# First attention of a fused vision and text block: where the projections of queries and keys stand among the steps

## The chip, the core and the metric

The program runs on one core of one Trainium2 chip. The metric is the time of one execution on the device in microseconds (us), less is better. Five engines work side by side, each through its own list of instructions in order: TensorE (PE, matmuls into PSUM banks; its weight loads are listed as PEld), VectorE (DVE), ScalarE (ACT), GpSimd (POOL, which here also issues DMAs) and SyncE (SP, DMAs only). They wait for one another on semaphores.

## The reference, cut to what matters

The model builds 16 sequences of 288 rows by 256 features (256 rows from an image, 32 from text), then runs attention, a latent attention with experts, a distance attention and a second set of experts. The change lies in the first attention alone:

```
def _L0_attn_ref(x, Wq, bq, Wk, bk, Wv, bv, Wo, bo):       # x: layer norm of h
    q = _split_heads(x @ Wq + bq, h)                        # 16 heads of 64
    k = _split_heads(x @ Wk + bk, h)
    v = _split_heads(x @ Wv + bv, h)
    pattern = jnp.einsum('bhid,bhjd->bhij', k, q) * scale
    prob = jax.nn.softmax(pattern, axis=-2)
    out = jnp.einsum('bhis,bhid->bhsd', prob, v)
    ...
    return concat @ Wo + bo
h = h + _L0_attn_ref(_layernorm(h, axis=-1), ...)
```

## The kernel before

`stage_attention` loops over the 16 sequences (`pe.Fori(0, B)` and the same on the other engines). One turn of the loop has 16 steps, hd = 2 to 17, one head each; since the work is a pipeline, a step holds work of several heads. Every fp32 value of the projections, the probabilities and the values is kept as two parts, high and low, so that a product is three matmuls (`matmul3`, lines 124 to 126): ACT writes the high part (`split_high`, line 115), DVE the low one (line 119, and line 1078 for queries and keys, where a bias is added).

In step hd, each engine does the following, in this order:

- **PE**: scores of head hd+1 (line 404, six matmuls), product of probabilities and values of head hd-2 (`pe_values`, `attn_p_o`), then the step's *extra*, then it transposes the probabilities of head hd (`pe_turn`, line 417, nine transposes into `attn_p_t`). `pe_turn` waits until DVE has made the low part of the head before (`copied2`), because there is one `attn_p_t`. After it come the *late* parts: the output projection (line 1036) in every fourth step.
- **ACT**: high part of the transposed probabilities of head hd-1 (line 115), scaling of head hd (line 471), exponentials of head hd+1 (line 446), then the extra.
- **DVE**: maxima of the scores of head hd+1 (line 490), low part of the transposed head hd-1 (line 119, `attn_prob_t`), every other step the bias of the output (line 507), the inverse of the sums (line 496), then the extra, then late parts: the sum into `h` (line 1123), the next sequence's norm (lines 717 to 729, steps 6 and 8).
- **POOL**: a third of the scaling (line 477), and the four DMAs (line 898) that copy a pair's keys from `k_of_pair` to `k_t`.

The extras come from dictionaries. With the four steps of a group called A (hd = 2, 6, 10, 14), B, C and D: A and C project the queries and the keys of one pair of heads, B the values of four heads in two pieces, and D has no extra but the output projection as a late part. Step 11 (a B) also transposes the next sequence's normed rows (`x_t`, line 973). A pair's queries and keys are projected three steps before its first scores.

Projections, scores, the output and `x_t` share five PSUM banks (`ring`), given out in the order of the list `order`; a use may start when the use five places earlier has been read (`Ring.claim`), whatever it was: scores are read when their exponential is done, queries and keys when their low part is done.

Of the kernel before, what the change touches and what calls it, by code (L numbers as in the profile page):

```python
# [30 lines left out]
S = IMG + TXT  # L31
# [4 lines left out]
KD = D // 128  # L36
# [22 lines left out]
def wait(eng, tally, b, n):  # L59

    if isinstance(b, int) and b * tally.per + tally.ahead + n <= 0:
        return
    eng.wait_ge(tally.sem, tally.now(b, n))
# [704 lines left out]
def stage_attention(nc, A, keep, sem, sb, pb):  # L768
# [31 lines left out]

    LEAD = 2
    steps = range(LEAD, NH + LEAD)
    qk_at = {hd: (hd + 4) // 2 for hd in steps if hd % 2 == 0}
    v_at = {hd: (hd + 1) // 4 for hd in steps if hd % 4 == 3}
    X_AT = NH - 5
    out_at = {hd: (hd - 5) // 4 for hd in steps if hd % 4 == 1}
# [1 line left out]
    order = []  # L808
    for hd in steps:
        order += [("s", hd + 1, j) for j in range(NJ)]  # L810
        order += [("q", qk_at[hd]), ("k", qk_at[hd])] if hd in qk_at else []
        order += [("v", v_at[hd], i) for i in range(2)] if hd in v_at else []
        order += [("x", k) for k in range(KD)] if hd == X_AT else []
        order += [("o", out_at[hd], i) for i in range(2)] if hd in out_at else []

    def at_use(*what):


        return order.index(what)
# [14 lines left out]
    while len(freed) % len(banks):  # L834
        freed.append(freed[-len(banks)])
    ring = Ring(banks, freed)
    qk_full, v_full = Tally(sem("qk_full"), 2 * KE), Tally(sem("v_full"), 2 * KV)

    out_done = Tally(sem("out_done"), 2 * KV)
    halves = (slice(0, 2), slice(2, NJ))  # L840
# [20 lines left out]
    with nc.Block() as block:  # L861
# [20 lines left out]
        @block.gpsimd  # L882
        def _(pool):
            pool.memset(minus_half[:, :], -0.5).then_inc(consts, 1)
            pool.memset(zero[:, :, :], 0.0).then_inc(zero_done, 1)
            pool.memset(ones[:, :], 1.0).then_inc(consts, 1)
            pool.memset(h[:, NT:NT + NJ], 0.0).then_inc(consts, 1)
            pool.memset(eps[:, :], LN_EPS).then_inc(consts, 1)
            pool.wait_ge(consts, 4)
            norm.pool_inverse(pool, eps, minus_half, at_first)  # L890

            def stack_keys(m):
                def stack(pool, b):
                    wait(pool, k_low, b, m + 1)
                    pool.sem_inc(k_seen, 1)
                    for i in range(2):
                        for half in range(2):
                            pool.dma_start(k_t[HD * half:HD * half + HD, m % 2, i], k_of_pair[HD * i:HD * i + HD, m % 2])\  # L898
                                .then_inc(k_stacked[m % 2].sem, 16)
                return stack  # L900

            late = {hd: stack_keys(m) for hd, m in qk_at.items()}
            stack_keys(KE)(pool, -1)
            stack_keys(KE + 1)(pool, -1)
            heads.pool_scale(pool, -1, NH)
            heads.pool_steps(pool, -1, late)
            late[6] = join(late[6], lambda pool, b: norm.pool_inverse(pool, eps, minus_half, at_turn(b)))
            with pool.Fori(0, B) as b:
                heads.pool_steps(pool, b, late)
            for i in range(2):  # L910
                pool.wait_ge(k_stacked[i].sem, 64 * (KE // 2 * B + 2 - i))

        @block.scalar
        def _(act):
            for i, (name, w, k, scale) in enumerate(raws):
                act.wait_ge(raw_in[i % 2], 16 * (i // 2 + 1))
                act.activation(w[:, 0, k], raw[:, i % 2], ACT.Copy, scale=scale).then_inc(raw_high, 1)
            act.wait_ge(w_in, 16 * 5)
            act.activation(bq[:, :], bq[:, :], ACT.Copy, scale=HD ** -0.5).then_inc(bq_done, 1)
            act.wait_ge(bq_done, 1)  # L920
            act.wait_ge(zero_done, 1)
            xs = keep["xs"].rearrange("(n p) d -> n p d", p=128)
            for i in range(0, xs.shape[0], 5):
                act.dma_start(xs[i:i + 5].rearrange("n p d -> p n d"), zero[:, :, :].to_broadcast([128, 5, D])).then_inc(xs_zeroed, 16)
            act.wait_ge(v_zeroed, 4)

            def x_parts(at):
                for k in range(KD):
                    act.wait_ge(turned_x.sem, at(turned_x, k + 1))
                    split_high(act, x_t[:, 0, k], ring.bank(at_use("x", k))[:, 0:S]).then_inc(x_high.sem, 1)  # L930

            def qk_parts(m):
                def parts(act, b):
                    wait(act, qk_full, b, 2 * m + 1)
                    for i in range(2):
                        r = slice(HD * i, HD * i + HD)
                        ins = act.activation(q_t[r, m % 2, i], ring.bank(at_use("q", m))[r, 0:S], ACT.Identity, bias=bq[r, m % KE:m % KE + 1])
                    ins.then_inc(q_high.sem, 1)
                    wait(act, qk_full, b, 2 * m + 2)
                    act.activation(k_of_pair[:, m % 2, 0], ring.bank(at_use("k", m))[:, 0:S], ACT.Identity, bias=bk[:, m % KE:m % KE + 1])\  # L940
                       .then_inc(k_high.sem, 1)
                return parts

            def v_parts(g):
                def parts(act, b):
                    for i in range(2):
                        wait(act, v_full, b, 2 * g + i + 1)
                        split_high(act, v_to(g, 0, i), full_v(g, i)).then_inc(v_high.sem, 1)
                return parts

            x_parts(at_first)
            qk_parts(KE)(act, -1)
            qk_parts(KE + 1)(act, -1)
            heads.act_exps(act, -1, NH)
            v_parts(KV)(act, -1)
            extra = {hd: qk_parts(m) for hd, m in qk_at.items()} | {hd: v_parts(g) for hd, g in v_at.items()}
            heads.act_steps(act, -1, extra)
            extra[X_AT] = join(extra[X_AT], lambda act, b: x_parts(at_turn(b)))
            with act.Fori(0, B) as b:
                heads.act_steps(act, b, extra)  # L960
            act.wait_ge(xs_zeroed, 16 * (xs.shape[0] // 5))

        @block.tensor
        def _(pe):
# [9 lines left out]
                                          ident[0:TR, 0:TR])  # L974
                    mm.then_inc(turned_x.sem, 1)

            def project_qk(m):
                def both(pe, b):
                    if m == KE:
                        wait(pe, x_low, b, KD)  # L980
                    for n, w in (("q", wq), ("k", wk)):
                        u = at_use(n, m)
                        ring.claim(pe, b, u)
                        for k in range(KD):
                            mm = matmul3(pe, ring.bank(u)[:, 0:S], parts(w, k, slice(128 * (m % KE), 128 * (m % KE) + 128)), parts(x_t, k),
                                         k == 0, k == KD - 1)
                        mm.then_inc(qk_full.sem, 1)
                return both

            def project_v(g):  # L990
                def values(pe, b):
# [51 lines left out]
            keys = lambda hd, part: k_t[:, hd // 2 % 2, hd % 2, part]  # L1043

            for m in range(KE, KE + 2):
                project_qk(m)(pe, -1)
                wait(pe, q_low, -1, m + 1)
                wait(pe, k_low, -1, m + 1)
            heads.pe_scores(pe, -1, NH, ring.claim, q(-1), keys)
            project_v(KV)(pe, -1)  # L1050
            extra = {hd: project_qk(m) for hd, m in qk_at.items()} | {hd: project_v(g) for hd, g in v_at.items()}
            heads.pe_steps(pe, -1, ring.claim, q(-1), keys, values(-1), ident, extra)

            wait(pe, heads.exp_done, -1, NJ * (NH + LEAD + 1))
# [8 lines left out]
        def _(dve):  # L1063
# [13 lines left out]
            def biased_low(to, full, bias, high):  # L1077
                return dve.scalar_tensor_tensor(out=to, in0=full, scalar=bias, in1=high.bitcast(F32), op0=ALU.add, op1=ALU.subtract)  # L1078

            def qk_parts(m):  # L1080
                def parts(dve, b):
                    wait(dve, q_high, b, m + 1)
                    for i in range(2):
                        r = slice(HD * i, HD * i + HD)
                        other = slice(HD * (1 - i), HD * (1 - i) + HD)
                        ins = biased_low(q_t[other, m % 2, i], ring.bank(at_use("q", m))[r, 0:S], bq[r, m % KE:m % KE + 1], q_t[r, m % 2, i])
                    ins.then_inc(q_low.sem, 1)
                    wait(dve, k_high, b, m + 1)
                    biased_low(k_of_pair[:, m % 2, 1], ring.bank(at_use("k", m))[:, 0:S], bk[:, m % KE:m % KE + 1], k_of_pair[:, m % 2, 0])\
                        .then_inc(k_low.sem, 1)  # L1090
                return parts
# [33 lines left out]

            next_tile = lambda b: lambda j: h[:, slot(b + 1, j)]
            out = lambda m: (o_t[:, m % 4], bv[:, m % KE:m % KE + 1])
            qk_parts(KE)(dve, -1)
            qk_parts(KE + 1)(dve, -1)
            heads.dve_first(dve)  # L1130
            v_parts(KV)(dve, -1)
            extra = {hd: qk_parts(m) for hd, m in qk_at.items()} | {hd: v_parts(g) for hd, g in v_at.items()}
            heads.dve_steps(dve, -1, out, extra)
            extra[X_AT] = join(extra[X_AT], lambda dve, b: x_parts(at_turn(b)))
            late = {hd: add(g) for hd, g in out_at.items()}
# [1736 lines left out]
```

## Time and profile before

| what | value |
|---|---|
| median of 3 runs | 4595.92 us (4595.81 to 4612.32) |
| the profiled execution's own time | 4605.2 us |
| its span, first to last instruction | 4603.5 us |
| loop of the first attention, from the first transpose of its first turn to the last | 237.09 to 1714.50 us |
| mean granted clock of TensorE over the span | 0.906 of full speed |

The profile is of one execution. Its own time is 1.7 us above its span and 9.3 us above the median of the runs. A start in the rows is counted from the span's start. A number in brackets at a row's end is how long the engine sat idle before it, and what released it. Matmul ends overlap the next start, so the length of a run of matmuls is read from start to start.

### The profile page before, as it was taken

How to read it: one execution, taken by the hardware profiler on the slowest of the kernel's cores; microseconds unless marked ns; L12 is line 12 of the kernel's file. 1: busy time of each engine (PE TensorE's matmuls, PEld its weight loads, DVE VectorE, ACT ScalarE, POOL GpSimd, SP SyncE). 2: the span in 40 equal slices, each digit the busy share in tenths (PEclk: the TensorE clock that was granted, in tenths of full speed). 3: DMA queues.
4: the chain of work that ended last, by engine and by line, in shares of the span. 5: the costliest groups of instructions: out<-in, count | busy, mean ns of one | idle time of the engine just before them, and what ended most of it. 6: DMA issues, size and time to landing. Idle time of an engine off the chain costs nothing. (4 is left out here: it accounts for less than half of the span.)

```text
span 4603.5 us, 85521 instructions
## 1 busy us (share of the span) xinstructions
PE 3650.2 (79%) x26274; PEld 3232.0 (70%) x26274; DVE 2785.4 (61%) x6520; ACT 2253.3 (49%) x5774; POOL 1245.9 (27%) x1630
## 2 busy tenths in 40 slices
PE   0198999999998987999999970898666129999989
PEld 0188888888888875777777750897444019899989
DVE  8366666666666665666666650565444765466656
ACT  0177776777677763555555530564222003344433
POOL 0033333333333330111111117222555016000034
PEclk9999999999999997999999985999777559999999
DMA  3722222222222220000000002554100001233333
GB/s 84 228 56 48 49 51 50 52 51 50 47 51 51 51 61 4 0 0 0 0 0 0 0 6 76 185 195 136 31 27 24 0 25 55 65 122 117 117 95 93
DMA packets 166608, 271.35 MB, mean 59 GB/s; under 512 B 28451, under 2 KB 101700, under 8 KB 165522
## 3 DMA queue, kind: packets, MB, share of 16 engines
q0 software_dynamic: 77088, 168.92, 14.0%
q1 hardware_dynamic: 74450, 88.04, 6.3%
q10 hardware_dynamic: 15008, 13.65, 0.9%
q8 instruction: 28, 0.46, 0.0%
q14 instruction: 34, 0.28, 0.0%
HBM read 124.04 MB, written 65.80 MB: 41 GB/s over the span
## 5 line engine op out<-in xcount | busy, mean ns | idle before, releaser
L446 ACT ACTIVATE attn_prob<-ring,attn_neg_max 96x288 f32<-96x288 f32 x777 | 375.6, 490 | 237.1 <-DVE attn_neg_max L490 237.1
L618 ACT ACTIVATE lat_prob<-lring,lat_neg_max 96x96 f32<-96x96 f32 (+2 forms) x795 | 275.9, 414 | 377.9 <-DVE lat_neg_max L651 377.9
L477 POOL TENSOR_SCALAR attn_prob<-attn_prob,attn_inv_sum 96x288 f32<-96x288 f32 x259 | 258.8, 999 | 692.0 <-DVE attn_inv_sum L496 683.2
L898 POOL DMA_DIRECT2D k_t<-k_of_pair x524 | 275.2, 536 | 320.1 <-DVE k_of_pair L1078 301.0
L417 PE MATMUL attn_p_t<-ident,attn_prob 96*96 96x96 f32 x2322 | 247.5, 254 | 140.0 <-DVE attn_prob_t L119 140.0
L651 DVE TENSOR_REDUCE lat_neg_max<-lring 96x1 f32<-96x96 f32 (+2 forms) x795 | 234.8, 346 | 170.5 <-PE lring L574 166.6
L417 PEld LDWEIGHTS attn_p_t<-ident,attn_prob 96*96 96x96 f32 x2322 | 214.9, 130 | 159.4 <-issue 158.5
L490 DVE TENSOR_REDUCE attn_neg_max<-ring 96x1 f32<-96x288 f32 x777 | 305.5, 444 | 10.5 <-PE ring L404 4.8
L591 PE MATMUL lat_p_o<-lat_prob_t,lv 96*32 96x288 f32 (+2 forms) x1578 | 305.8, 330 | 0.0
L115 ACT ACTIVATE attn_prob_t<-attn_p_t 96x864 fp32r<-96x864 f32 x257 | 227.6, 885 | 122.3 <-PE attn_p_t L417 120.8
L404 PE MATMUL ring<-k_t,q_t 128*96 128x288 f32 x1554 | 276.1, 313 | 3.0 <-DMA k_t<-k_of_pair 2.2
L119 DVE TENSOR_TENSOR attn_prob_t<-attn_p_t,attn_prob_t 96x864 fp32r<-96x864 f32 x257 | 268.0, 1043 | 0.0
L573 PE MATMUL lring<-lk_t,lq_t 128*96 128x96 f32 (+2 forms) x1590 | 264.7, 291 | 3.2 <-ACT t_t L1314 2.5
L1881 ACT ACTIVATE ex_act<-ex_p_g 128x384 f32<-128x384 f32 (+1 forms) x256 | 123.5, 482 | 273.6 <-PE ex_p_u L126 189.2
L2075 POOL DMA_INDIRECT xs<-rows,slots x192 | 179.2, 933 | 270.6 <-issue 251.6
L471 ACT ACTIVATE attn_prob<-attn_prob,attn_inv_sum 96x288 f32<-96x288 f32 x516 | 245.1, 524 | 0.0
L591 PEld LDWEIGHTS lat_p_o<-lat_prob_t,lv 96*32 96x32 f32 x1578 | 151.9, 109 | 131.1
L1036 PE MATMUL ring<-wo,o_t 128*96 128x256 f32 x768 | 238.1, 466 | 0.0
L1123 DVE TENSOR_TENSOR h<-ring,h 96x512 f32 (+1 forms) x128 | 70.9, 554 | 272.8 <-PE ring L1036 179.7
L124 PE MATMUL attn_p_o<-attn_prob_t,v 96*128 96x288 f32 x768 | 229.1, 298 | 0.0
L125 PE MATMUL attn_p_o<-attn_prob_t,v 96*128 96x288 f32 x768 | 228.8, 298 | 0.0
L126 PE MATMUL attn_p_o<-attn_prob_t,v 96*128 96x288 f32 x768 | 228.6, 298 | 0.0
(421 smaller groups left out, 11720.0 us busy)
## 6 DMA issues: line engine op xcount, KB each, us to landing
k_t<-k_of_pair POOLq DMA_DIRECT2D x524, 144.0 KB, 2.9
ex_raw<-in_L_ffn_ew POOLq DMA_DIRECT2D x48, 512.0 KB, 4.5
xs<-zero_rows ACTq DMA_DIRECT2D x20, 640.0 KB, 8.7
ex_x<-xs SPq DMA_DIRECT2D x32, 384.0 KB, 5.8
ys<-ex_y SPq DMA_DIRECT2D x32, 384.0 KB, 2.6
ex_x<-xs SPq DMA_DIRECT2D x32, 360.0 KB
ys<-ex_y SPq DMA_DIRECT2D x32, 360.0 KB, 4.8
sh_x<-rows SPq DMA_DIRECT2D x32, 288.0 KB, 3.8
```

Of the source, the lines that this page charges most:

```text
L119: return dve.tensor_tensor(to, src, high.bitcast(F32), ALU.subtract)
L404: mm = pe.matmul(self.scores(hd, j), q(hd, j), k(hd, part), start=part == 0, stop=part == 1)
L417: mm = pe.transpose(self.p_t[:, at:at + TR], self.prob[:, hd % 2, j, TR * kt:TR * kt + TR], ident[0:TR, 0:TR])
L446: act.activation(self.prob[:, hd % 2, j], self.scores(hd, j), ACT.Exp, bias=self.neg_max[:, hd % 2, j:j + 1], accum_out=self.row_sum[:, hd ...
L471: act.activation(p, p, ACT.Copy, scale=self.inv_sum[:, hd % 2, j:j + 1]).then_inc(self.scaled.sem, 1)
L477: pool.tensor_scalar(p, p, self.inv_sum[:, hd % 2, 2:3], None, ALU.mult).then_inc(self.scaled2.sem, 1)
L490: dve.tensor_reduce(self.neg_max[:, hd % 2, j:j + 1], self.scores(hd, j), AX.X, ALU.max, negate=True).then_inc(self.max_done.sem, 1)
L573: pe.matmul(to, q(hd, j), k(hd, part, TR * (j + 1)), start=part == 0, stop=False)
L591: mm = pe.matmul(self.p_o[g % 2][at:at + self.hw, TR * kt:S], v(hd, kt), self.prob_t[:, hd % 2, self.col[kt]:self.col[kt] + S - TR * kt], ...
L618: act.activation(self.prob[:, hd % 2, self.row[j]:self.row[j] + TR * (j + 1)], self.place(hd, j), ACT.Exp, bias=self.neg_max[:, hd % 2, j: ...
L898: pool.dma_start(k_t[HD * half:HD * half + HD, m % 2, i], k_of_pair[HD * i:HD * i + HD, m % 2])\
L1036: mm = pe.matmul(to, o_t[:, m % 4, TR * j:TR * j + TR], wo[:, m], start=m % 2 == 0, stop=m % 2 == 1 and m != KE - 1)
```

## The change

Keys stay in the even steps (A and C), three steps before their use. Queries go to the odd steps (B and D), two steps before their use. So A and C project keys alone, B queries and values, D queries, and D's output projection stays where it was. The semaphore that told of both projections becomes two, the functions for both are cut in two, and `order`, which gives out the banks, follows the new places. Before the loop each pair's keys now come ahead of its queries. Nothing is added or left out.

```
-    qk_at = {hd: (hd + 4) // 2 for hd in steps if hd % 2 == 0}
+    k_at = {hd: (hd + 4) // 2 for hd in steps if hd % 2 == 0}
+    q_at = {hd: (hd + 3) // 2 for hd in steps if hd % 2}
...
         order += [("s", hd + 1, j) for j in range(NJ)]
-        order += [("q", qk_at[hd]), ("k", qk_at[hd])] if hd in qk_at else []
+        order += [("k", k_at[hd])] if hd in k_at else []
+        order += [("q", q_at[hd])] if hd in q_at else []
         order += [("v", v_at[hd], i) for i in range(2)] if hd in v_at else []
...
-    qk_full, v_full = Tally(sem("qk_full"), 2 * KE), Tally(sem("v_full"), 2 * KV)
+    q_full, k_full, v_full = Tally(sem("q_full"), KE), Tally(sem("k_full"), KE), Tally(sem("v_full"), 2 * KV)
+
+    def all_extra(k_parts, q_parts, v_parts):
+
+        extra = {hd: k_parts(m) for hd, m in k_at.items()} | {hd: q_parts(m) for hd, m in q_at.items()}
+        for hd, g in v_at.items():
+            extra[hd] = join(extra[hd], v_parts(g))
+        return extra
...
-            late = {hd: stack_keys(m) for hd, m in qk_at.items()}
+            late = {hd: stack_keys(m) for hd, m in k_at.items()}
...
-            extra = {hd: project_qk(m) for hd, m in qk_at.items()} | {hd: project_v(g) for hd, g in v_at.items()}
+            extra = all_extra(project_k, project_q, project_v)
```

On ACT (`k_parts`, `q_parts`) and DVE the same cut is made with the same instructions.

On PE, the last step of the loop (hd = 17, a D): before, the transposes (L417) follow the values' product (`attn_p_o`) directly.

```order
L124 MATMUL attn_p_o<-attn_prob_t,v 128x288
L125 MATMUL attn_p_o<-attn_prob_t,v 128x288
L126 MATMUL attn_p_o<-attn_prob_t,v 128x288
L63 REGISTER_ALU
L417 MATMUL attn_p_t<-ident,attn_prob 96x96 x3
```

The same place in the changed kernel:

```order
L126 MATMUL attn_p_o<-attn_prob_t,v 128x288
L63 REGISTER_ALU
L124 MATMUL ring<-x_t,wq 128x288
L125 MATMUL ring<-x_t,wq 128x288
L126 MATMUL ring<-x_t,wq 128x288
L124 MATMUL ring<-x_t,wq 128x288
L125 MATMUL ring<-x_t,wq 128x288
L126 MATMUL ring<-x_t,wq 128x288
L63 REGISTER_ALU
L417 MATMUL attn_p_t<-ident,attn_prob 96x96 x3
```

Six matmuls of the queries' projection (`wq`) now stand between the product and the transposes; they have left step C.

On DVE, the end of step hd = 8 (a C, the one that also norms the next sequence's rows, L729), before the maxima of step D, as a difference:

```order
 L496 RECIPROCAL attn_inv_sum<-attn_row_sum 96x3
 L63 REGISTER_ALU
-L1078 SCALAR_TENSOR_TENSOR q_t<-ring,bq,q_t 64x288 x2
-L1078 SCALAR_TENSOR_TENSOR k_of_pair<-ring,bk,k_of_pair 128x288
+L1095 SCALAR_TENSOR_TENSOR k_of_pair<-ring,bk,k_of_pair 128x288
 L727 REGISTER_ALU
 L729 TENSOR_SCALAR xn<-h,ln_mv,ln_inv 96x256 x3
```

The queries' low part (two instructions) has left the end of step C; the keys' stays.

On DVE, the end of step hd = 7 (a B), before the maxima of step C, as a difference:

```order
 L63 REGISTER_ALU
 L496 RECIPROCAL attn_inv_sum<-attn_row_sum 96x3
+L1095 SCALAR_TENSOR_TENSOR q_t<-ring,bq,q_t 64x288 x2
 L119 TENSOR_TENSOR v<-ring,v 96x8x64
 L119 TENSOR_TENSOR v<-ring,v 96x4x64
```

The queries' low part now stands ahead of the values' low parts in step B.

## Rows read from the trace of the kernel before

**Rows 1.** The page's head: the whole execution.
```profile
span 4603.5 us, 85521 instructions
```
**Rows 2.** Whom PE waited for in the loop, 237.09 to 1714.50 us: us, times, longest.
```profile
PE attn_p_t L417 <- DVE attn_prob_t L119: 136.5, 80, 2.7
```
**Rows 3.** Timeline of PE, steps A to D of one group.
```profile
957.96 0.29 PE L124 MATMUL attn_p_o<-attn_prob_t,v 96*128 96x288 f32 x1
...
963.48 0.28 PE L124 MATMUL ring<-wv,x_t 128*96 128x256 f32 x1
...
965.61 0.91 PE L417 MATMUL attn_p_t<-ident,attn_prob 96*96 96x96 f32 x9
...
967.15 0.30 PE L124 MATMUL attn_p_o<-attn_prob_t,v 96*128 96x288 f32 x1
...
968.34 0.30 PE L124 MATMUL ring<-x_t,wq 128*128 128x288 f32 x1
...
969.14 0.29 PE L124 MATMUL ring<-x_t,wk 128*128 128x288 f32 x1
...
969.95 0.91 PE L417 MATMUL attn_p_t<-ident,attn_prob 96*96 96x96 f32 x9
970.63 1.01 PE L404 MATMUL ring<-k_t,q_t 128*96 128x288 f32 x6
971.48 0.30 PE L124 MATMUL attn_p_o<-attn_prob_t,v 96*128 96x288 f32 x1
...
974.55 0.94 PE L417 MATMUL attn_p_t<-ident,attn_prob 96*96 96x96 f32 x9 [1.72 <-DVE attn_prob_t L119]
```
**Rows 4.** Timeline of DVE, the same group.
```profile
958.79 1.04 DVE L119 TENSOR_TENSOR attn_prob_t<-attn_p_t,attn_prob_t 96x864 fp32r<-96x864 f32 x1
...
965.73 1.02 DVE L119 TENSOR_TENSOR v<-ring,v 96x512 fp32r<-96x512 f32 x2 [0.38 <-ACT v L115]
...
967.93 1.04 DVE L119 TENSOR_TENSOR attn_prob_t<-attn_p_t,attn_prob_t 96x864 fp32r<-96x864 f32 x1
...
970.66 1.05 DVE L1078 SCALAR_TENSOR_TENSOR q_t<-ring,bq,q_t 64x288 fp32r<-64x288 f32 x2 [0.57 <-ACT q_t L937]
971.74 0.52 DVE L1078 SCALAR_TENSOR_TENSOR k_of_pair<-ring,bk,k_of_pair 128x288 fp32r<-128x288 f32 x1
972.18 1.17 DVE L490 TENSOR_REDUCE attn_neg_max<-ring 96x1 f32<-96x288 f32 x3
973.27 1.04 DVE L119 TENSOR_TENSOR attn_prob_t<-attn_p_t,attn_prob_t 96x864 fp32r<-96x864 f32 x1
```
**Rows 5.** Timeline of ACT, steps B and C of the same group.
```profile
964.66 0.20 ACT L446 ACTIVATION_READ_ACCUMULATOR attn_prob<-ring,attn_neg_max 96x1 f32 x1
...
969.63 1.00 ACT L937 ACTIVATE q_t<-ring,bq 64x288 fp32r<-64x288 f32 x2
970.66 0.50 ACT L940 ACTIVATE k_of_pair<-ring,bk 128x288 fp32r<-128x288 f32 x1
```
**Rows 6.** Timeline of PE, transposes of steps 7 (B) and 9 (D) of one turn.
```profile
1010.65 0.94 PE L417 MATMUL attn_p_t<-ident,attn_prob 96*96 96x96 f32 x9 [0.75 <-DVE attn_prob_t L119]
...
1020.59 1.18 PE L417 MATMUL attn_p_t<-ident,attn_prob 96*96 96x96 f32 x9 [2.66 <-DVE attn_prob_t L119]
```
**Rows 7.** Timeline of DVE, end of step 11.
```profile
1035.13 0.81 DVE L119 TENSOR_TENSOR x_t<-ring,x_t 128x288 fp32r<-128x288 f32 x2
```
In the last group a row is: stretch, its length, busy us (instructions) of PE, PEld, DVE, ACT and POOL, then the granted clock of TensorE as a share of full speed, the DMA share and GB/s.

**Rows 8.** Windows behind the waits of steps 7 and 9, of two turns, of the loop.
```profile
1010.65:1020.59 9.94, 7.28 (x61) 7.04 (x61) 8.31 (x20) 8.14 (x23) 4.29 (x7) 1.00 0.21 46
...
1021.15:1024.56 3.41, 3.41 (x13) 2.38 (x12) 0.00 (x0) 1.74 (x3) 0.92 (x1) 0.50 0.17 44
...
237.09:328.48 91.39, 82.79 (x614) 75.84 (x612) 62.49 (x139) 66.82 (x179) 33.61 (x50) 0.96 0.23 53
328.48:424.17 95.69, 87.18 (x614) 78.45 (x612) 62.50 (x139) 67.23 (x179) 34.17 (x51) 0.91 0.22 49
...
237.09:1714.50 1477.41, 1340.14 (x9741) 1221.37 (x9738) 996.35 (x2216) 1066.14 (x2838) 540.01 (x798) 0.94 0.22 51
```

More of the change, by code:

```diff
@@ L930, in x_parts, with q_parts @@
                     split_high(act, x_t[:, 0, k], ring.bank(at_use("x", k))[:, 0:S]).then_inc(x_high.sem, 1)
-            def qk_parts(m):
+            def q_parts(m):
                 def parts(act, b):
-                    wait(act, qk_full, b, 2 * m + 1)
+                    wait(act, q_full, b, m + 1)
                     for i in range(2):
@@ L938, in parts, with k_parts @@
                     ins.then_inc(q_high.sem, 1)
-                    wait(act, qk_full, b, 2 * m + 2)
+                return parts
+            def k_parts(m):
+                def parts(act, b):
+                    wait(act, k_full, b, m + 1)
                     act.activation(k_of_pair[:, m % 2, 0], ring.bank(at_use("k", m))[:, 0:S], ACT.Identity, bias=bk[:, m % KE:m % KE + 1])\
@@ L951, in _ @@
             x_parts(at_first)
-            qk_parts(KE)(act, -1)
-            qk_parts(KE + 1)(act, -1)
+            for m in range(KE, KE + 2):
+                k_parts(m)(act, -1)
+                q_parts(m)(act, -1)
             heads.act_exps(act, -1, NH)
             v_parts(KV)(act, -1)
-            extra = {hd: qk_parts(m) for hd, m in qk_at.items()} | {hd: v_parts(g) for hd, g in v_at.items()}
+            extra = all_extra(k_parts, q_parts, v_parts)
             heads.act_steps(act, -1, extra)
@@ L975, in turn_x, with project, pair @@
                     mm.then_inc(turned_x.sem, 1)
-            def project_qk(m):
-                def both(pe, b):
+            def project(n, w, full, m):
+                def pair(pe, b):
                     if m == KE:
                         wait(pe, x_low, b, KD)
[L981 to L988, printed above, removed]
+                    u = at_use(n, m)
+                    ring.claim(pe, b, u)
+                    for k in range(KD):
+                        mm = matmul3(pe, ring.bank(u)[:, 0:S], parts(w, k, slice(128 * (m % KE), 128 * (m % KE) + 128)), parts(x_t, k),
+                                     k == 0, k == KD - 1)
+                    mm.then_inc(full.sem, 1)
+                return pair
+            project_k = lambda m: project("k", wk, k_full, m)
+            project_q = lambda m: project("q", wq, q_full, m)
             def project_v(g):
@@ L1045, in _ @@
             for m in range(KE, KE + 2):
-                project_qk(m)(pe, -1)
+                project_k(m)(pe, -1)
+                project_q(m)(pe, -1)
                 wait(pe, q_low, -1, m + 1)
@@ L1078, in biased_low, with q_parts @@
                 return dve.scalar_tensor_tensor(out=to, in0=full, scalar=bias, in1=high.bitcast(F32), op0=ALU.add, op1=ALU.subtract)
-            def qk_parts(m):
+            def q_parts(m):
                 def parts(dve, b):
@@ L1087, in parts, with k_parts @@
                     ins.then_inc(q_low.sem, 1)
+                return parts
+            def k_parts(m):
+                def parts(dve, b):
                     wait(dve, k_high, b, m + 1)
@@ L1127, in _ @@
             out = lambda m: (o_t[:, m % 4], bv[:, m % KE:m % KE + 1])
-            qk_parts(KE)(dve, -1)
-            qk_parts(KE + 1)(dve, -1)
+            for m in range(KE, KE + 2):
+                k_parts(m)(dve, -1)
+                q_parts(m)(dve, -1)
             heads.dve_first(dve)
             v_parts(KV)(dve, -1)
-            extra = {hd: qk_parts(m) for hd, m in qk_at.items()} | {hd: v_parts(g) for hd, g in v_at.items()}
+            extra = all_extra(k_parts, q_parts, v_parts)
             heads.dve_steps(dve, -1, out, extra)
```

## The prediction, made before the changed kernel ran

> **What bounds the kernel now.** I started from the page's head, which gives the span [rows 1], and asked whom PE waits for while the first attention loops, since PE is the busiest engine there. One kind of wait is left: the transposes wait for DVE's low part of the head before, 80 times, 136.5 us in all [rows 2], five waits a turn over 16 turns. The timeline of a group shows where. In steps A, B and C the transposes follow the projection with no idle time. In step D they stand 1.72 us late [rows 3]: PE has only scores (970.63 to 971.48, 0.85) and values (1.19, read from 967.15 to 968.34), while DVE still works off step C's extra. There DVE's queries (1.05) and keys (0.52), the maxima (1.17) and the low part (1.04) stand in one row without a gap from 970.66 to 974.31 [rows 4]; PE starts 0.24 later, at 974.55. So the wait in D is the price of C's extra, on DVE, and of D's having no extra, on PE. In the norm's group D waits 2.66 and B 0.75 [rows 6]. The other three groups are like the plain one.
>
> The waits have a second price. Behind step 9's wait the granted clock is 0.50, that is 1.2 GHz in place of 2.4 [rows 8], and PE's matmuls there, mostly the output projection, take twice as long. Two turns of the same instructions show what that costs: one takes 91.39 us at a mean clock of 0.96, another 95.69 at 0.91 [rows 8]. Time at the low level is twice the missing share: 7.3 and 17.2 us. So 4.30 us more for 9.9 us of low clock, 0.43 us for each. The loop's mean is 0.94 over 1477.41 us [rows 8]: 177 us at the low level, and 177 x 0.43 = 77 us lost. Behind step 7's 0.75 us the clock stays at 1.00 until the next wait [rows 8].
>
> **The change, part by part.** No instruction is added or removed, so PE's sum of work is the same. What counts is each step's balance between PE's run and DVE's, and both move.
>
> *Step D.* PE gets the queries' six matmuls ahead of its transposes: 0.80 of cover (968.34 to 969.14) [rows 3]. DVE loses the queries' low part from the end of C, 1.05 [rows 4], and ACT the high part of 1.00 ahead of the keys' [rows 5]; the keys' matmuls still end where C's transposes begin, so the keys' parts can follow them at once. Together 1.85 us against a wait of 1.72: it goes. I take 0.10 as what is left, for hand-overs.
>
> *Step C.* The other side. PE loses 0.80 of cover. Before, DVE's low part ended at 967.93 + 1.04 = 968.97; with 0.24 PE could have started at 969.21 and came at 969.95, so there were 0.74 of slack [rows 3, 4]. That alone leaves a wait of 0.06. Step B also ends with one thing more on ACT and DVE: the queries' parts ahead of the values'. In B the transposes move back by the queries' 0.80. ACT's exponentials ended at 964.86, 0.75 ahead of the transposes at 965.61 [rows 3, 5], hence 1.55 ahead of them then; the queries' high part (1.00) ends 0.55 ahead, their low part (1.05) 0.50 behind, the values' low part (1.02) 1.52 behind. Before it ended at 966.75, 1.14 behind [rows 4]. So DVE may leave B up to 0.38 later, which is also the idle time it now has there. The wait in C is between 0.06 and 0.44; I take the middle, 0.25.
>
> *Step A.* PE keeps scores, values and keys. Values start at 957.96, so without the queries PE is ready at 957.96 + 1.19 + 0.80 = 959.95. DVE's low part ends at 958.79 + 1.04 = 959.83 [rows 3, 4]; with 0.24 that is 960.07. Wait: about 0.13. The output projection and its sum on DVE, which stand in front of it, don't move.
>
> *Step B* gets 0.80 more on PE ahead of its transposes, more than the 0.75 it ever waited [rows 6]: no wait.
>
> A plain group then waits 0.13 + 0.25 + 0.10 = 0.48, say 0.5, in place of 1.72. In the norm's group D waited 2.66 - 1.72 = 0.94 longer than in a plain one; I leave that, 1.44. In the group with `x_t`, DVE has 0.81 more at the end of B [rows 7], and PE its transposes; between 0 and 0.81, I take 0.4 more for C, 0.9. A turn: 2 x 0.5 + 1.44 + 0.9 = 3.3 us, over 16 turns 53. Before it was 136.5 [rows 2]. **Saved in waits: 83 us.** The bounds: twice that left (30 saved), or 1.5 a turn left (112 saved).
>
> *The clock.* What is left is in pieces of 0.1 to 1.0 us. Behind 0.75 the clock stayed up, and behind 2.66 it fell [rows 8]. I take it to stay up in the whole loop: **77 us**. The bounds: 0, or half of the low time, 89.
>
> The Trainium skill speaks against this last term. Its page "TensorE: Matmul & The Clock Gate", section "A second HAM failure mode: psum-queue depth-cycling", says that in a kernel that goes round PSUM banks, frequent short idles between groups of matmuls are enough to make the clock go back and forth. By that rule the 77 us stay lost. This trace agrees with it for the long waits only.
>
> *Costed at nothing.* The banks: a use waits for what stood five places earlier. In B the second piece of the values now takes the bank of the same step's first scores, so it waits for their exponential. Before, all three exponentials of B ended at 964.86, and the second piece begins after two thirds of the values' run of 2.13, at 964.90 [rows 3, 5]; with the queries ahead it begins 0.80 later, so some 0.8 is spare even for the last. In A the last scores take the bank of D's queries, whose low part has the time of the output projection to end. The keys' DMAs on POOL start with the keys' low part, which comes no later against its step than before, three steps ahead of use. Queries are needed two steps ahead, some 9 us; their chain of ACT and DVE takes 2. Work ahead of the loop changes order only.
>
> *Sum.* The profiled execution took 4605.2 us, 1.7 more than its span. 4605.2 - 83 - 77 = 4445. The median of the runs is 9.3 lower than that execution, so 4436 is my forecast for the median, 3.5% less.
>
> **The rivals.**
>
> *The clock falls all the same.* The short waits, or the transposes beside them, are enough. Then 4595.9 - 83 = 4513. For it: the page above, and that C and D now each wait shortly, 4 us apart. Against it: B's 0.75 and the transposes behind it, with the clock at 1.00 [rows 8].
>
> *The wait moves from D to C.* Step B has queries and values on ACT (1.00 and the values') and on DVE (1.05 and 1.02). If none of it fits into idle time, DVE leaves B 1.00 + 1.05 - 0.80 = 1.25 later against the transposes, and C waits 0.06 + 1.25 = 1.3. A plain group waits 1.5; a turn 2 x 1.5 + 2.4 + 1.9 = 7.3, 117 us of 136.5. With half of the clock's loss back, 4595.9 - 20 - 38 = 4538; with none of it, 4576. Against it: ACT's exponentials end 0.75 ahead of the transposes already, and DVE sat idle 0.38 ahead of the values' low part [rows 4, 5].
>
> *Slower: the values' second piece waits for its bank.* The new claim ties PE, ahead of its transposes, to an exponential of the same step. If that were w us late, PE would stop w in each B, 64 w in all; the gain is gone at 160 / 64 = 2.5 us. That needs the first exponential more than 4 us later than in the rows. At w = 3 the time is 4436 + 192 = 4628. Nothing in the profile speaks for it but the position in the list of banks.
>
> **How the numbers follow.** The forecast's case (waits down to 1.5 to 6 us a turn, clock up nearly everywhere) has 0.83; the clock's rival 0.07, the wait moved to C 0.07 (of which 0.04 ends below the mark), the bank's 0.03. What a measurement of this kernel can tell from no change is about 0.5%, 23 us. Faster by more than that: 0.83 + 0.07 + 0.03 = 0.93; within it 0.04; slower 0.03. The range: at the low end 1.5 us a turn left and 89 us from the clock, 4595.9 - 112 - 89 = 4395, taken as 4390; at the high end twice 3.3 left (30 saved) and 77 from the clock, 4489, taken as 4490. It leaves out about 0.17.
>
> **What would show it.** In the trace after: PE's wait for DVE's low part in the loop falls from 136.5 to some 50 us, spread over A, C and D, with none in B; D's plain wait is at most 0.3; the norm's group keeps the longest waits, about 1 us in D; the granted clock of the loop is near 1.00, and turns take about 82 us with little difference between them; DVE's and ACT's busy time is the same. The prediction is wrong if C's plain wait is over 1 us, if the values' second piece waits for an exponential, or if the clock falls behind waits of under 1 us.

## The result, and the profile after

The changed kernel takes 4433.45 us (median of 4 runs, 4431.82 to 4434.27), the kernel before 4595.86 (4 runs): a ratio of 0.9638, 95% interval 0.9616 to 0.9660. The forecast was 4436, between 4390 and 4490. The profiled span fell from 4603.5 [rows 1] to 4431.2 us, by 172.3. The loop of the first attention, 237.77 to 1546.88 us, accounts for 168.3 of it. The stages behind it are 4.7 us shorter and the part ahead of it is 0.7 longer, for reasons that no run here shows.

Whom PE waits for in that loop now (us, times, longest):

```profile
PE attn_p_t L417 <- DVE attn_prob_t L119: 23.9, 50, 0.9
PE attn_p_t L417 <- issue: 1.7, 10, 0.2
```

Of 136.5 us [rows 2] 25.6 are left (as listed; what a listed wait leaves out stands below). The windows, as in [rows 8]: two turns and the loop.

```profile
320.22:402.56 82.34, 80.44 (x614) 73.58 (x613) 63.38 (x139) 67.44 (x178) 33.74 (x50) 1.00 0.25 57
402.56:484.94 82.38, 80.47 (x615) 73.55 (x614) 63.38 (x139) 67.46 (x178) 33.75 (x50) 1.00 0.25 57
237.77:1546.88 1309.11, 1278.47 (x9745) 1170.56 (x9744) 1009.15 (x2214) 1074.50 (x2836) 537.57 (x798) 1.00 0.25 57
```

The granted clock is 1.00 in the whole loop, where it was 0.94 (the trace's record of the clock has no low stretch in it), and the turns, which took 91.4 to 95.7 us, now differ by hundredths. DVE and ACT are as busy as before (1009 us against 996, 1075 against 1066): nothing was made cheaper.

The timeline of PE shows a plain group's steps B, C and D, then the transposes of C and D in the norm's group (steps 8 and 9):

```profile
902.43 0.91 PE L417 MATMUL attn_p_t<-ident,attn_prob 96*96 96x96 f32 x9
903.12 1.01 PE L404 MATMUL ring<-k_t,q_t 128*96 128x288 f32 x6
...
905.16 0.30 PE L124 MATMUL ring<-x_t,wk 128*128 128x288 f32 x1
...
906.26 0.94 PE L417 MATMUL attn_p_t<-ident,attn_prob 96*96 96x96 f32 x9
906.99 1.02 PE L404 MATMUL ring<-k_t,q_t 128*96 128x288 f32 x6
...
909.05 0.30 PE L124 MATMUL ring<-x_t,wq 128*128 128x288 f32 x1
...
909.91 0.94 PE L417 MATMUL attn_p_t<-ident,attn_prob 96*96 96x96 f32 x9
910.69 2.76 PE L1052 MATMUL ring<-wo,o_t 128*96 128x256 f32 x12
...
926.03 0.94 PE L417 MATMUL attn_p_t<-ident,attn_prob 96*96 96x96 f32 x9 [0.30 <-DVE attn_prob_t L119]
930.62 0.94 PE L417 MATMUL attn_p_t<-ident,attn_prob 96*96 96x96 f32 x9 [0.83 <-DVE attn_prob_t L119]
```

In D the queries begin at 909.05, take 0.80, and the transposes follow at 909.91: the 1.72 us of [rows 3] are gone but for 0.06. In C the keys begin at 905.16, so PE is ready at 905.96 and starts at 906.26, 0.30 later. Gaps in brackets are counted from a modelled end of the matmul before, which reaches past the next start (one projection matmul is drawn 0.30 us long, and six take 0.80). So the short ones stand in no bracket and are read from starts like this, and each one in a bracket is 0.16 too short: in [rows 3] the values end at 971.48 + 1.19 = 972.67 and D's transposes start at 974.55, 1.88 us later, where 1.72 is listed. The output projection behind D now takes 2.4 us (910.69 to 913.10, where the next scores start).

DVE beside it, as in [rows 4]:

```profile
901.86 1.05 DVE L1095 SCALAR_TENSOR_TENSOR q_t<-ring,bq,q_t 64x288 fp32r<-64x288 f32 x2 [0.57 <-ACT q_t L946]
902.94 1.02 DVE L119 TENSOR_TENSOR v<-ring,v 96x512 fp32r<-96x512 f32 x2
903.88 1.17 DVE L490 TENSOR_REDUCE attn_neg_max<-ring 96x1 f32<-96x288 f32 x3
904.97 1.04 DVE L119 TENSOR_TENSOR attn_prob_t<-attn_p_t,attn_prob_t 96x864 fp32r<-96x864 f32 x1
906.87 0.17 DVE L496 RECIPROCAL attn_inv_sum<-attn_row_sum 96x3 f32<-96x3 f32 x1 [0.85 <-ACT attn_prob L446]
907.10 0.52 DVE L1095 SCALAR_TENSOR_TENSOR k_of_pair<-ring,bk,k_of_pair 128x288 fp32r<-128x288 f32 x1
907.53 1.17 DVE L490 TENSOR_REDUCE attn_neg_max<-ring 96x1 f32<-96x288 f32 x3
908.63 1.04 DVE L119 TENSOR_TENSOR attn_prob_t<-attn_p_t,attn_prob_t 96x864 fp32r<-96x864 f32 x1
```

At the end of C only the keys stand ahead of the maxima. At the end of B the queries' low part stands ahead of the values', which end at 903.96, 1.53 us behind the transposes of 902.43, where it was 1.14: that is C's wait.

### The profile page after: what moved, and what is told of

It reads as the page before. It is cut to its first block and busy times, and to the rows that moved or that the text cites. A ratio compares the mean times of both kernels' runs of the same rounds, so it can differ in the third digit from the quotient of the medians.

```text
span 4431.2 us, 85489 instructions
## 1 busy us (share of the span) xinstructions
PE 3587.9 (81%) x26274; PEld 3179.7 (72%) x26274; DVE 2800.0 (63%) x6520; ACT 2261.4 (51%) x5774; POOL 1244.0 (28%) x1630
## 5 line engine op out<-in xcount | busy, mean ns | idle before, releaser
L417 PE MATMUL attn_p_t<-ident,attn_prob 96*96 96x96 f32 x2322 | 240.4, 249 | 31.4 <-DVE attn_prob_t L119 25.8
L417 PEld LDWEIGHTS attn_p_t<-ident,attn_prob 96*96 96x96 f32 x2322 | 197.7, 126 | 68.1 <-issue 64.0
L119 DVE TENSOR_TENSOR ex_w<-ex_raw,ex_w 128x1024 fp32r<-128x1024 f32 x112 | 136.8, 1221 | 148.5 <-ACT ex_w L115 146.1
L404 PEld LDWEIGHTS ring<-k_t,q_t 128*96 128x96 f32 x1554 | 205.6, 163 | 20.0 <-issue 7.3
```

The costliest lines, as they stand in the source:

```text
L119: return dve.tensor_tensor(to, src, high.bitcast(F32), ALU.subtract)
L404: mm = pe.matmul(self.scores(hd, j), q(hd, j), k(hd, part), start=part == 0, stop=part == 1)
L417: mm = pe.transpose(self.p_t[:, at:at + TR], self.prob[:, hd % 2, j, TR * kt:TR * kt + TR], ident[0:TR, 0:TR])
```

## Experiments

My theory was that D's wait is the sum of PE's missing cover and DVE's extra work, and that the clock's loss follows from the long waits. Two others stood against it: that one of the two sides alone makes the gain, and that the clock's gain has another cause in the change. All ratios are to the kernel before, run on the same chip. The experiments ran on more than one chip, so differences of a few us between two of them are read from the loops of their traces.

**cover_only: PE's side alone.** The kernel before, with six matmuls more in each D that nobody reads. Nothing is left out.

```
+        order += [("d", out_at[hd])] if hd in out_at else []
         order += [("o", out_at[hd], i) for i in range(2)] if hd in out_at else []
...
+            extra |= {hd: unread(g) for hd, g in out_at.items()}     # claims a bank, six matmuls of wq and x_t
```

> The kernel before, with six more matmuls of the queries' shape in every step D, ahead of the transposes, into a bank of their own turn in the ring; nobody reads them. PE gets the cover, DVE and ACT keep step C's queries. My theory (cover and relief both count, and the clock follows the long waits): plain D waits 1.72 - 0.80 = 0.9 us, the norm's 1.9; PE's work grows by 0.80 in each of 64 steps, 51 us, and the waits fall by as much, so the loop gains only what the clock gives back, some three quarters of 65 us: 4545 us. If cover alone explains the change: plain D wait near 0. If the clock's loss has nothing to do with the wait's length: the granted clock stays 0.94 in the loop and the time at 4596.

Measured: 4536.37 us, ratio 0.9856 (0.9817 to 0.9894). The loop's waits and its window:

```profile
PE attn_p_t L417 <- DVE attn_prob_t L119: 83.5, 79, 1.9
PE ring L404 <- DVE h L1136: 7.7, 15, 0.5
...
234.58:1644.42 1409.84, 1317.76 (x10124) 1228.51 (x10122) 995.80 (x2216) 1063.65 (x2838) 540.14 (x798) 1.00 0.24 53
```

The waits fall by 53 us, what 64 x 0.80 of idle matmuls take. PE has that much more to do and waits that much less, and the loop is still 67.6 us shorter than 1477.41 [rows 8]. What is left, some 66 us, is the clock's, now at 1.00 after rounding. The trace's record of the clock says the same: 14 us of the loop are at the low level, in four stretches, where it was 167 in 35; 153 us less, at the 0.43 of the prediction, are 66. So cover alone is not the change's whole gain, and the clock's share is real: here nearly nothing else was gained.

**read_later and read_later_2: DVE's and ACT's side alone.** PE projects as before; C's queries are read by ACT and DVE in D.

```
+    q_at = {hd: (hd + 4) // 2 for hd in steps if hd % 2 == 0}
+    q_read_at = {hd: (hd + 4) // 2 for hd in steps if hd % 4 == 2} | {hd: (hd + 3) // 2 for hd in steps if hd % 4 == 1}
...
-            extra = all_extra(k_parts, q_parts, v_parts)
+            extra = all_extra(k_parts, q_parts, v_parts, q_read_at)
```

> The other half alone: PE projects queries and keys in A and C as before, but step C's queries are read by ACT and DVE in step D, behind D's exponentials and inverse; A is left as it was. DVE and ACT get the relief, PE gets no cover. My theory: plain D waits 1.72 - 1.05 = 0.7 us, the norm's 1.6, B's 0.75 stays: 64 x 1.05 = 67 us less waiting, and most of the clock's loss back (55): 4475 us. If cover alone explains the change: D still waits 1.7 and the time stays at 4596.

Measured: 4697.46 us, ratio 1.0209 (1.0169 to 1.0249): slower, which no theory had. Its waits of PE in the loop, and one D with the output projection behind it:

```profile
PE ring L1051 <- DVE q_t L1094: 91.5, 63, 1.7
PE attn_p_t L417 <- DVE attn_prob_t L119: 70.6, 79, 1.6
...
447.64 0.94 PE L417 MATMUL attn_p_t<-ident,attn_prob 96*96 96x96 f32 x9 [0.70 <-DVE attn_prob_t L119]
450.19 2.83 PE L1051 MATMUL ring<-wo,o_t 128*96 128x256 f32 x12 [1.60 <-DVE q_t L1094]
```

D's transposes wait 0.70, as worked out. But the edit made a wait of its own: five places back in the list of banks from the output projection stand C's queries, and now PE waits for their low part. The bank list was forgotten in the plan of the experiment, not in the change. So the run was made again with one unwritten place in the list:

```
+        order += [("d", q_read_at[hd])] if hd in out_at else []
         order += [("o", out_at[hd], i) for i in range(2)] if hd in out_at else []
...
-               "x": lambda k: (x_low, k + 1)}
+               "x": lambda k: (x_low, k + 1), "d": lambda m: (q_low, m + 1)}
```

> The run read_later again without the wait that it made: there the output projection's first piece claimed the bank of C's queries, which are now read only at the end of D. One place more in the list of banks in every D, which nothing is written to and which counts as free when those queries are read, gives the output projection C's keys' bank and the step's first scores' bank in place of it. My theory: plain D waits 0.7 us as in read_later, the norm's 1.6, B's 0.75; the output projection waits for nothing; the loop's waits fall from 136.5 to 16 x 4.5 = 72 us and the clock falls seldom, behind some of the norm's: about 4475 us. If the delayed reading itself holds up step A (its maxima stand behind D's queries on DVE), A's transposes wait instead and it stays above 4530.

Measured: 4484.94 us, ratio 0.9761 (0.9743 to 0.9778). Its waits:

```profile
PE attn_p_t L417 <- DVE attn_prob_t L119: 70.6, 79, 1.6
PE ring L404 <- DVE h L1144: 7.7, 15, 0.5
...
237.16:1591.50 1354.34, 1275.38 (x9740) 1184.57 (x9738) 1001.75 (x2214) 1077.01 (x2835) 540.43 (x798) 0.99 0.25 56
```

The relief alone takes 1.02 of D's 1.72 us, and the clock rises to 0.99. Neither side is the whole: relief leaves 0.70, cover leaves 0.90, both together leave 0.06. By starts, as that 0.06 is read, the wait was 1.88, relief leaves 0.86 and cover 1.06: 1.02 and 0.82 taken off, and 1.88 less both is 0.04. The two sides add up.

**half: only C's queries go to D.** A projects both as before, B values only.

```
+    q_at = {hd: (hd + 4) // 2 for hd in steps if hd % 4 == 2} | {hd: (hd + 3) // 2 for hd in steps if hd % 4 == 1}
```

> Only step C's queries go to D; A projects queries and keys as before, B only values. My theory: C's remaining wait in the changed kernel (0.1 to 0.3) comes from the queries that B carries, so here C waits at most 0.1; D as in the changed kernel (0.1, the norm's 0.9); B's wait in the norm's group comes back (0.75), A has none. A turn waits about 1.9 us, as in the changed kernel: 4433 us, within 8. If C's wait comes from the cover of 0.80 that C itself lost, it stays at 0.2 to 0.3 and the time is 4440 or more.

Measured: 4426.47 us, ratio 0.9623 (0.9609 to 0.9636), the loop 1300.85 us against 1309.11. Transposes of B, C and D in the norm's group, and the loop:

```profile
590.39 0.94 PE L417 MATMUL attn_p_t<-ident,attn_prob 96*96 96x96 f32 x9 [0.72 <-DVE attn_prob_t L119]
594.03 0.94 PE L417 MATMUL attn_p_t<-ident,attn_prob 96*96 96x96 f32 x9
598.87 0.94 PE L417 MATMUL attn_p_t<-ident,attn_prob 96*96 96x96 f32 x9 [1.08 <-DVE attn_prob_t L119]
...
237.87:1538.72 1300.85, 1269.87 (x9740) 1170.65 (x9738) 1001.98 (x2214) 1070.23 (x2835) 537.48 (x798) 1.00 0.26 58
```

C has no listed wait in any turn, though it lost the same 0.80 of cover; by starts it waits 0.06 to 0.13. So the listed wait in C of the changed kernel needs the queries that B carries. The queries of A bring nothing by their move; those of C bring all of it.

**keys_odd: the mirror.** Queries in even steps, keys in odd ones.

```
-    k_at = {hd: (hd + 4) // 2 for hd in steps if hd % 2 == 0}
-    q_at = {hd: (hd + 3) // 2 for hd in steps if hd % 2}
+    k_at = {hd: (hd + 3) // 2 for hd in steps if hd % 2}
+    q_at = {hd: (hd + 4) // 2 for hd in steps if hd % 2 == 0}
```

> The mirror: queries in the even steps (three ahead of use), keys in the odd ones (two ahead). PE's cover in D is the same 0.80, DVE's relief at the end of C only 0.52 (the keys' low part) in place of 1.05. My theory: plain D waits about 1.72 - 0.80 - 0.52 = 0.4, the norm's 1.3, C nearly nothing, B nothing: some 3 us a turn in place of 1.8, clock up, 4452 us. If which of the two is moved makes no difference: 4433. If the keys' DMAs can't land in two steps, the scores wait for k_t and it is slower than that.

Measured: 4526.78 us, ratio 0.9835 (0.9797 to 0.9874): 75 us above my figure. The waits of PE, one of them on PE's timeline, and POOL's issue of the keys that it waits for:

```profile
PE ring L404 <- DMA k_t<-k_of_pair: 45.8, 43, 4.3
PE attn_p_t L417 <- DVE attn_prob_t L119: 30.5, 62, 1.2
...
422.62 1.00 PE L404 MATMUL ring<-k_t,q_t 128*96 128x288 f32 x6 [0.80 <-DMA k_t<-k_of_pair]
...
417.84 2.10 POOL L907 DMA_DIRECT2D k_t<-k_of_pair  x4
```

The third case of the expectation holds: two steps are often too short for keys, in 43 of the 128 pairs by the listed waits. POOL ends its four issues at 419.94 and the scores start 2.7 us later, 0.80 after they could. Queries need no DMA, so they are the ones that can move.

**delay_1 and delay_2: the wait put back into the changed kernel.** One DVE instruction that nobody reads, at the end of every C, over 800 and 1600 numbers a partition.

```
+            def unread(dve, b):
+                dve.tensor_tensor(raw[:, 0:2, 0:800], raw[:, 0:2, 0:800], raw[:, 0:2, 0:800], ALU.max)   # 0:1 in delay_1
```

> The changed kernel with one DVE instruction of about 1.0 us (a maximum over 800 numbers that nobody reads) at the end of every step C, so that D's transposes wait again: about 1.0 us in the plain groups and 1.9 in the norm's. The wait itself costs 64 x 1.0 = 64 us: 4497 us if the clock never falls. My theory: the clock stays up behind waits of 1.0 and falls behind some of the norm's 1.9, which costs up to 16 x 2 = 30 more: 4497 to 4530. If the clock falls behind every wait of about 1 us that stands ahead of the output projection: 4560.

> As delay_1, with one DVE instruction of about 1.9 us: plain D waits 1.9 to 2.0 us and the norm's 2.8, a little more than in the kernel before. The waits cost 64 x 1.9 = 122 us: 4555 if the clock stays up. My theory: the clock falls behind these waits as it did before, for some 60 to 75 us more: 4615 to 4630. If the clock's loss before came from something else that the change removed (the place of the queries' matmuls), it stays up here: 4555.

Measured: 4500.17 (ratio 0.9787, 0.9744 to 0.9830) and 4623.92 us (1.0049, 1.0034 to 1.0065). The loops' waits, of delay_1 and then of delay_2:

```profile
PE attn_p_t L417 <- DVE attn_prob_t L119: 78.0, 98, 1.7
```
```profile
PE attn_p_t L417 <- DVE attn_prob_t L119: 129.9, 99, 2.6
```

A turn of delay_1, then two turns of delay_2 with unlike clocks:

```profile
323.27:409.18 85.91, 80.59 (x615) 73.51 (x614) 66.75 (x143) 67.67 (x178) 33.73 (x50) 1.00 0.24 55
```
```profile
328.28:425.29 97.01, 88.38 (x615) 77.98 (x614) 70.14 (x143) 67.88 (x178) 34.87 (x51) 0.91 0.22 49
425.29:516.18 90.89, 82.26 (x615) 74.72 (x612) 70.11 (x143) 67.82 (x178) 32.85 (x49) 0.98 0.23 52
```

With the queries in their new places and long waits in D, the low clock is back, at the price found before: 6.12 us for 17.5 - 3.6 = 13.9 us of low clock, 0.44 us for each. So the place of the matmuls is not what raised the clock; the long waits' absence is. With 0.7 to 1.0 us in three D of four, delay_1 costs 67 us more than the changed kernel, of which 54 are listed waits (78.0 - 23.9). Its clock has six low stretches in the loop, some 20 us, all behind the norm's D, which waits 1.7 us there.

**norm_in_d and half_norm: the last long wait.** The next sequence's norm moves on DVE into the steps D, ahead of the inverse, where DVE is idle; half_norm does that on top of half.

```
-            late[6] = lambda dve, b: norm.dve_stats(...)
-            late[8] = lambda dve, b: norm.dve_apply(...)
+            early[5] = lambda dve, b: norm.dve_stats(...)
+            early[9] = lambda dve, b: norm.dve_apply(...)
...
+            if hd in (early or {}):
+                early[hd](dve, b)
             self.dve_inverse(dve, b, hd + 1)
```

> The changed kernel with the next sequence's norm on DVE moved: the statistics from the end of step 6 into step 5, the normed rows from the end of step 8 into step 9, both ahead of the inverse, where DVE sits idle 0.5 us for the exponentials and 0.6 for the queries' high part. My theory: the 0.88 us that D waits in the norm's group is the price of the normed rows at the end of C; it goes, with 0.1 in A and 0.1 in C: 16 x 1.1 = 17 us less, 4416. If the later inverse holds up the scaling or the queries, A or D waits instead and the time stays at 4433.

> Both: only step C's queries go to D, and the norm stands in D's idle time. My theory: B's 0.75 and D's 0.9 in the norm's group go, C waits at most 0.1: under 0.5 us a turn in place of 1.8, some 22 us less than the changed kernel, 4411. If the idle time in D is not real: 4433 or more.

Measured: 4414.86 us (0.9589, 0.9576 to 0.9602) and 4397.71 us (0.9568, 0.9550 to 0.9587). The waits of PE in the loop of norm_in_d, then of half_norm with its window:

```profile
PE attn_p_t L417 <- DVE attn_prob_t L119: 5.1, 17, 0.3
```
```profile
PE attn_p_t L417 <- POOL attn_prob L477: 0.8, 1, 0.8
...
236.15:1505.92 1269.77, 1266.49 (x9740) 1170.89 (x9738) 1001.57 (x2214) 1070.42 (x2835) 537.04 (x798) 1.00 0.26 59
```

The normed rows were the price of step 9's wait, as thought. half_norm beats both kernels, by 4.3% and, by the ratios, by 0.7%: its PE is busy 1266.49 of 1269.77 us. Waits of some 15 us are still in it by starts, 0.04 to 0.2 in each C and D, which a busy PE hides. It came out 13 us below its expectation: by starts the waits fell from 53 us in the changed kernel to 15, and only 25 of these 38 us are listed.

## Why the prediction was right

*The bound.* The loop was held up by D's transposes and by the clock behind them, and both were given back. half_norm gives the loop almost without either, 1269.77 us. The loop before was 1477.41 [rows 8]; of the 207.6 between them 136.5 are listed waits, and some 71 are left over for the clock.

*Step D.* Predicted 0.10 left, measured 0.06. read_later_2 and cover_only show both terms at their size: relief 1.02 of the 1.05, cover 0.82 of the 0.80 (0.90 left).

*Step C.* Predicted between 0.06 and 0.44, taken 0.25; in the plain group above 0.30. The upper bound's chain was exact in its middle (the values' low part 1.53 behind the transposes, worked out as 1.52), but before the change DVE had waited a little for C's scores too, so less of it reached C's transposes.

*The norm's group.* Predicted 0.94 above a plain one; D's listed wait there is 0.83 to 0.90, by starts 1.04, some 0.97 above a plain one.

*Steps A and B.* The output projection and its sum in front of A did not move; A's wait of 0.13 is nowhere listed; by starts it is nothing in the turn's first group, 0.13 in the last, 0.18 in that with `x_t`, and twice the forecast in the norm's, where the keys begin at 915.28, take 0.80, and the transposes come 0.25 later:

```profile
915.28 0.30 PE L124 MATMUL ring<-x_t,wk 128*128 128x288 f32 x1
...
916.33 0.94 PE L417 MATMUL attn_p_t<-ident,attn_prob 96*96 96x96 f32 x9
```

B's 0.75 is gone, as the queries' cover said, and half, which has no queries in B, has it again.

*The sizes.* The 53 us left were for the most part worked out from starts, and by starts 53 are left: in each step, from the end of the run of matmuls in front (its last start and one spacing) to the first transpose, added over the 256 steps. Listed are 25.6, because each listed wait is 0.16 short and the shortest are not listed. By group it came out less well: a turn has 0.40 and 0.52 in the plain groups (forecast 0.5 each), 1.74 in the norm's (1.44), 0.70 in that with `x_t` (0.9). That these add up to the forecast's 3.3 is in part luck.

What was mis-sized is the other end. 136.5 is a sum of listed waits, and by starts the same 80 waits took 149, so the saving was 96 and not 83: the prediction set a listed sum against one read from starts. The clock's term of 77 was some 5 too large. 0.94 is 0.943 after rounding; by the trace's record of the clock 167 us of the loop were at the low level and not 177, and at 0.43 that is 72. 96 and 72 make the 168 of the loop.

The total is closer than its terms, by luck. From one profiled execution to the other, 4605.2 to 4432.8, 172 us were saved, 12 more than the 160 forecast: 13 too few in the waits, 5 too many in the clock, 4 outside the loop. The forecast then took off 9.3 for the median, but the changed kernel's profiled execution lies 0.7 below its median, so there was nothing to take off. The kernel before ran, among the experiments, 4591.2 us at a granted clock of 0.909 and 4618.4 at 0.904; so the 9.3 was probably clock loss too, which the 77 had already counted. The two errors, 12 and 10, nearly cancel, and 4436 lies 3 from 4433.

*The rivals.* The clock did not fall behind the changed kernel's short waits: the loop's clock is 1.00. The Trainium skill's rule of frequent short idles ("TensorE: Matmul & The Clock Gate", "A second HAM failure mode: psum-queue depth-cycling") does not show at this kernel's short waits, nor at those of 0.9 us in cover_only; delay_2's waits bring the clock's swings back. In cover_only all four low stretches stand at the norm's D, which waits 1.85. But waits under 1 us are not harmless everywhere. read_later_2's loop has ten low stretches; five stand behind the norm's D (1.61), and the other five behind the last D of a turn, where PE waited 0.70 for the transposes and 0.51 for the next scores:

```profile
311.60 0.94 PE L417 MATMUL attn_p_t<-ident,attn_prob 96*96 96x96 f32 x9 [0.70 <-DVE attn_prob_t L119]
...
317.79 1.40 PE L404 MATMUL ring<-k_t,q_t 128*96 128x288 f32 x6 [0.51 <-DVE h L1144]
...
318.20:321.60 3.40, 3.40 (x16) 3.40 (x15) 2.38 (x5) 1.55 (x6) 0.67 (x1) 0.50 0.00 0
```

So this rival was nearer than the prediction's one observation against it (step 7's 0.75) made it look. Whether one of these two waits or both together bring the clock down was not tested.

The wait did not move to C as a whole, since DVE's and ACT's idle time in B took most of it. The values' second piece never waited for its bank: no such wait is listed. The same kind of wait is what made read_later slower, at another place of the list.

## What to carry to other kernels

Where one engine waits for another in every fourth step, look at both sides of that step: the work that the waiting engine could do first, and the work that the late engine has queued ahead. Moving one extra from the step before into the starved step changes both, and only the half of the move that does this pays. Before a reader of a shared bank is moved, follow the list of banks one round on; before a producer is moved, add up its copies and DMAs to its first use.

## What the runs showed of the hardware

The low clock costs more than its share in the waits lets one think: in cover_only, with 51 us of useless matmuls added, the kernel is 58 us faster, because waits of 1.7 became 0.9 (2.7 became 1.9 in the norm's group) and the granted clock went from 0.94 to 1.00. read_later, with 0.70 ahead of D's transposes and 1.60 behind them, has a turn with a granted clock of 0.88, lower than any turn of the kernel before; whether that comes from two waits standing close together or from their sum of 2.3 is not shown:

```profile
333.22:434.84 101.62, 91.33 (x615) 80.50 (x613) 62.98 (x139) 68.03 (x179) 34.19 (x51) 0.88 0.20 46
```
